# Setup loads in the constants' block, normalisation ahead of the transposes, and the next unit's bias behind the maxima of steps 8 and 13

**Trace summary.** The page is one execution under the profiler, slowest core; times in us unless marked ns, Lnnn a source line. Parts: engine busy times, 40 slices in busy tenths (PEclk is TensorE's granted clock), DMA queues, the critical chain, the costliest instruction groups (busy, mean ns, idle before and its releaser), DMA issues. The chain is left out here.

```text
span 2049.5 us, 39646 instructions
## 1 busy us (share of the span) xinstructions
PE 1828.5 (89%) x14976; PEld 1296.7 (63%) x14976; DVE 1522.5 (74%) x2913; ACT 1216.8 (59%) x2016; POOL 956.0 (47%) x946
## 2 busy tenths in 40 slices
PE   3289999999999998679999999899999989688758
PEld 3246666666666665357888877777777778544544
DVE  3378878788787875677888878899999878555345
ACT  0166566666666563257777867678788868422312
POOL 1148668576676765246777756743333330000000
PEclk7599999999999999779999989999999999789979
DMA  1311000000100000576555544444444435033622
GB/s 54 78 30 30 15 15 15 15 15 16 30 15 15 1 1 1 139 98 154 132 131 139 138 88 114 115 114 103 109 104 102 104 97 123 2 107 86 162 75 84
DMA packets 86120, 152.03 MB, mean 74 GB/s; under 512 B 26696, under 2 KB 62808, under 8 KB 81196
## 3 DMA queue, kind: packets, MB, share of 16 engines
q1 hardware_dynamic: 81606, 130.49, 25.9%
q10 hardware_dynamic: 4326, 19.02, 3.7%
HBM read 121.58 MB, written 27.91 MB: 73 GB/s over the span
## 5 line engine op out<-in xcount | busy, mean ns | idle before, releaser
L1053 DVE CUSTOM_DVE_ANT_0 attn_prob<-attn_score,heads_bias 100x1444 f32<-100x1444 f32 x256 | 424.4, 1658 | 112.4 <-PE attn_score L847 109.5
L976 ACT ACTIVATE attn_prob<-attn_prob,attn_nmax 100x1444 f32<-100x1444 f32 x256 | 383.9, 1500 | 108.1 <-DVE attn_nmax L1053 99.9
L1371 POOL TENSOR_TENSOR attn_acc<-attn_acc,attn_z 121x400 f32<-121x400 f32 (+2 forms) x352 | 366.4, 1041 | 66.8 <-ACT attn_z L1535 19.7
L857 PEld LDWEIGHTS attn_ring<-k_ident,attn_prob 100*121 100x121 f32 (+1 forms) x3072 | 371.6, 189 | 26.8 <-issue 3.3
L857 PE MATMUL attn_ring<-k_ident,attn_prob 100*121 100x100 f32 (+1 forms) x3072 | 371.1, 271 | 0.6
L1528 ACT ACTIVATE attn_z<-attn_score,attn_bias 121x400 f32<-121x400 f32 (+2 forms) x416 | 246.4, 593 | 205.9 <-PE attn_score L1409 203.1
L1409 PE MATMUL attn_score<-attn_Q,attn_kT 128*121 128x400 f32 (+2 forms) x832 | 349.3, 503 | 3.4 <-DVE attn_rm L1597 3.2
L1420 PE MATMUL attn_av<-attn_z,attn_V 121*128 121x400 f32 (+2 forms) x832 | 351.7, 508 | 0.0
L1597 DVE SCALAR_TENSOR_TENSOR attn_rm<-attn_score,attn_bias,attn_rm 121x400 f32<-121x400 f32 (+2 forms) x384 | 242.2, 631 | 124.5 <-ACT attn_z L1528 121.7
L969 ACT COPY attn_pT<-attn_ring 121x400 f32<-121x400 f32 x428 | 207.5, 490 | 101.9 <-PE attn_ring L857 90.2
L788 POOL TENSOR_TENSOR attn_pT<-attn_pT,heads_GT 121x400 f32<-121x400 f32 x201 | 206.2, 1041 | 129.3 <-ACT attn_pT L969 128.6
(11 more groups left out here) (417 smaller groups left out, 2414.4 us busy)
## 6 DMA issues: line engine op xcount, KB each, us to landing
heads_stack<-keyparts SPq DMA_DIRECT2D x192, 270.8 KB
keyparts<-heads_kparts SPq DMA_DIRECT2D x16, 1083.0 KB, 5.7
ffn_G<-gates SPq DMA_DIRECT2D x64, 200.0 KB, 3.5
heads_keys<-ctxT ACTq DMA_DIRECT2D x14, 722.0 KB, 10.4
ctxT<-attn_ctxT SPq DMA_DIRECT2D x8, 722.0 KB, 3.3
attn_kT<-ctxT SPq DMA_DIRECT2D x8, 722.0 KB, 9.9
attn_ctx<-in_ctx SPq DMA_DIRECT2D x8, 665.5 KB
attn_V<-in_ctx SPq DMA_DIRECT2D x8, 665.5 KB
```

Source lines behind the costliest of these rows:

```text
L857: i_ = nc.tensor.transpose(ps[0:kc, x * T:(x + 1) * T], prob[:, s % NP, c0:c0 + kc], ident[0:T, 0:T])
L976: nc.scalar.activation(p, p, ACT.Exp, bias=nmax[:, n % 2, h_:h_ + 1], scale=-1.0, accum_out=den[:, n % 2, h_:h_ + 1]).then_inc(prob_ready, 1)
L1053: v.tensor_tensor_reduce(prob[:, s % NP, :], s_ps[0:T, 0:S2], bias[n % 2][:], 1.0, FLT_MAX, ALU.add, ALU.min, nmax[:, n % 2, h_:h_ + 1]).t ...
L1371: nc.gpsimd.tensor_tensor(a[0:kc, :], a[0:kc, :], zz[0:kc, c, :], ALU.add).then_inc(summed, 1)
```

**Starting point.**

| | us |
|---|---|
| median of the runs | 2049.07 |
| the profiled execution, its own time | 2051.22 |
| its span | 2049.5 |
| TensorE / VectorE / ScalarE / GpSimd busy | 1828.5 / 1522.5 / 1216.8 / 956.0 |
| TensorE busy in 0 to 57 us | 21.10 |
| TensorE busy in 57 to 75 us | 0.37 |
| TensorE busy in 130 to 740 us (attention of layer 0) | 606.59 of 610.00 |
| TensorE / VectorE busy in 850 to 1260 us (layer 1) | 383.26 / 327.48 of 410.00 |
| TensorE / VectorE busy in 1300 to 1690 us (mostly layer 2) | 368.48 / 345.10 of 390.00 |
| mean granted TensorE clock, share of full speed, over 0 to 57 / 57 to 75 / 75 to 100 / 100 to 130 us | 0.73 / 0.50 / 0.55 / 0.89 |

**Reference program.**

```python
# layer 0: queries from x, keys and values from [norm(context) ; norm(norm(x))*g2+b2], 16 heads, softmax
x = x + tanh(g_xattn[0]) * attention0(x, context, latents, mask_BxS2_bk0)
x = x + tanh(g_ffn[0]) * experts0(x)
# layer 1: 16 heads of 8, per batch entry; the mask is an int32 matrix of 100 x 1444
s = q1 @ k1.T * scale + (mask_BxSxS2_ik1[b] - 1) * 1e9;  p = softmax(s) * fside_BxSxS2_0[b]
# layer 2: the same shape, the bias is a matrix of 100 x 1444 less a pad flag times the largest float
s = q2 @ k2.T * scale + fside_SxS2_0 - mask_BxS2_bf0[b] * FLT_MAX;  p = softmax(s)
# layer 3: attention in one head, and experts
```

**Change tried.** The first block also issues x, the weights, the key mask and the first context; normalisation comes second and waits for x alone; the loads of later layers are issued in the attention's block behind the second context's. The pad scaling of the bias is a function of its own, at step 9 behind the maximum of step 8; the rest is at step 13 behind the maximum of step 13.

```diff
-def constants(nc, K, ins):
+def constants(nc, K, ins, first_loads, zero, zeroed):
...
                 sp.dma_start(K["gate"][:, 4:8], bcast_rows(ins["g_ffn"], P, 4)).then_inc(ld, 16)
+                first_loads(sp)
...
+                nc.vector.memset(zero, 0.0).then_inc(zeroed, 1)
                 for name in ("ident", "hm", "lt4", "lt8", "tri", "ones"):
...
-def normalise(nc, K, name, XN, XT, affine=None, side="left", loads=None):
+def normalise(nc, K, name, XN, XT, affine=None, side="left", loads=None, ready=None):
...
+                if ready:
+                    dve.wait_ge(*ready)
...
+    def scale_pad(self, pool, n):
+
+        pool.wait_ge(self.ld_mask, (n + 1) * 16)
+        self.nc.gpsimd.tensor_scalar(self.bias[n % 2][:], self.pad[:], FLT_MAX, None, ALU.mult).then_inc(self.pad_scaled, 1)
+
     def build_bias(self, pool, n):
...
-        pool.wait_ge(self.ld_mask, (n + 1) * 16)
         if n < B:
+            pool.wait_ge(self.ld_mask, (n + 1) * 16)
             i_ = g.tensor_scalar(b, b.bitcast(I32), -NEG_MASK, NEG_MASK, ALU.mult, ALU.add)
...
-            g.tensor_scalar(b, self.pad[:], FLT_MAX, None, ALU.mult).then_inc(self.pad_scaled, 1)
             pool.wait_ge(self.pad_scaled, n - B + 1)
             i_ = g.tensor_tensor(b, b, self.Gp[:], ALU.subtract)
...
-                            if h_ == 12:
-                                if n:
-
-                                    pool.wait_ge(max_ready, n * H)
+
+
+                            if h_ == 9 and n + 1 >= B:
+                                pool.wait_ge(max_ready, n * H + 9)
+                                self.scale_pad(pool, n + 1)
+                            if h_ == 13:
+                                pool.wait_ge(max_ready, n * H + 14)
                                 self.build_bias(pool, n + 1)
...
-                sp.dma_start(keep[:], ins["mask_BxS2_bk0"]).then_inc(ld_mask, 16)
-                sp.wait_ge(zeroed, 1)
-                load(0)
                 for n in range(B):
...
-                        load(n + 1)
+                        load_context(sp, ins, n + 1, cn, ld_ctx)
+                    if n == 0:
+                        for x in later:
+                            x.load(sp)
...
+            def first_loads(sp):
+                sp.dma_start(K["X"][:], ins["x"].rearrange("b t d -> t b d")).then_inc(x_loaded, 16)
+                for to, src in loads:
+                    sp.dma_start(to, src).then_inc(w_loaded, 16)
+                sp.dma_start(W["keep"][:], ins["mask_BxS2_bk0"]).then_inc(W["ld_mask"], 16)
+                sp.wait_ge(zeroed, 1)
+                load_context(sp, ins, 0, W["ctx"], W["ld_ctx"])
+
+            constants(nc, K, ins, first_loads, W["ctx"][96:KC, NC_CTX - 1, :], zeroed)
+            normalise(nc, K, "ln0a", W["lat"], W["latT"], affine=(ins["L0_xattn_g2"], ins["L0_xattn_b2"]),
+                      ready=(x_loaded, 16))
...
+            transposes(nc, K, "L0t", jobs, before=(w_loaded, 16 * len(loads)))
             fold_heads(nc, K, W, wqT, wkT, wvT, wout)
-        normalise(nc, K, "ln0a", W["lat"], W["latT"], affine=(ins["L0_xattn_g2"], ins["L0_xattn_b2"]))
...
-        begin_loads(nc, [feed1, W1, W2, feed, attention3])
-        attention0(nc, K, W, ins, ctxT_dram, W1, W2, feed1)
+        attention0(nc, K, W, ins, ctxT_dram, W1, W2, feed1, [feed1, W1, W2, feed, attention3])
...
-        constants(nc, K, ins)
-        load(nc, "x", [(K["X"][:], ins["x"].rearrange("b t d -> t b d"))])
```

More of the change, by code:

```diff
@@ L1224, with attention0 @@
           {0: (0, 1), 1: (1, 2), 2: (2, 4), 3: (4, 6), 9: (6, 7), 10: (7, 9), 11: (9, 11), 12: (11, 12)}]
-def attention0(nc, K, W, ins, ctxT_dram, W1, W2, feed1):
+def attention0(nc, K, W, ins, ctxT_dram, W1, W2, feed1, later):
     ident, X, gate = K["ident"], K["X"], K["gate"][0:T, 0:1]
@@ L1287, in attention0 @@
         Y = [sb(f"Y{i}", [P, GT4]) for i in range(2)]
-        cn, stage = sb("ctx", [KC, NC_CTX, D]), sb("ctxT", [P, S2])
+        cn, stage = W["ctx"], sb("ctxT", [P, S2])
         st, mv, rs = sb("st", [KC, NC_CTX, 6]), sb("mv", [KC, NC_CTX, 2]), sb("rs", [KC, NC_CTX])
-        keep, keepf = sb("keep", [B, S2], U8), sb("keepf", [B, S2])
-        MB, ones, marks = sb("bias", [KC, NCH0, B]), sb("ones", [KC, 2]), sb("marks", [1, 2])
+        keep, keepf = W["keep"], sb("keepf", [B, S2])
+        MB, ones, marks = sb("bias", [KC, NCH0, B]), sb("ones", [KC, 2]), sb("marks", [1, 1])
         s_ps, r_ps = s_.banks("score", R0), s_.banks("ring", 2)
         m_ps, av_ps = s_.banks("max", 1)[0], s_.banks("av", 2)
-        ready, zeroed, cleared = sem("ready"), sem("zeroed"), sem("cleared")
-        ld_ctx, ld_mask, stored = sem("ctx_loaded"), sem("mask_loaded"), sem("ctxT_stored")
+        ready, cleared = sem("ready"), sem("cleared")
+        ld_ctx, ld_mask, stored = W["ld_ctx"], W["ld_mask"], sem("ctxT_stored")
         keep_ready = sem("keep_ready")
@@ L1658, in _ @@
                     v.memset(t[:], 0.0).then_inc(cleared, 1)
-                v.memset(cn[96:KC, NC_CTX - 1, :], 0.0).then_inc(cleared, 1)
                 for t in z:
@@ L1663, in _ @@
                 v.memset(MB[:, NC_CTX, :], 0.0).then_inc(cleared, 1)
-                dve.wait_ge(cleared, 8)
-                v.memset(marks[:, 0:1], 0.0).then_inc(zeroed, 1)
+                dve.wait_ge(cleared, 7)
                 dve.wait_ge(ld_mask, 16)
                 v.tensor_copy(keepf[:], keep[:]).then_inc(keep_ready, 1)
-                v.memset(marks[:, 1:2], 0.0).then_inc(ready, 1)
+                v.memset(marks[:], 0.0).then_inc(ready, 1)
                 for c in range(NC_CTX):
@@ L2220, in down, with load_context @@
         return self.rawd[:].rearrange("p c d -> p (c d)")
[L2223 to L2229, removed]
+def load_context(sp, ins, n, to, loaded):
+    m = (NC_CTX - 1) * KC
+    sp.dma_start(to[:, 0:NC_CTX - 1, :], ins["ctx_1024"][n, 0:m, :].rearrange("(c p) d -> p c d", p=KC)).then_inc(loaded, 16)
+    sp.dma_start(to[0:LAST, NC_CTX - 1, :], ins["ctx_1024"][n, m:S2, :]).then_inc(loaded, 16)
 def layer0_attention(nc, K, ins, ctxT_dram, feed, W1, W2, feed1, attention3):
@@ L2234, in layer0_attention @@
         W = {"qk": s.sb("qk", [P, NH, D]), "vo": s.sb("vo", [P, NH, D]), "g1": s.sb("g1", [P, D]),
-             "b1": s.sb("b1", [P, D]), "lat": s.sb("lat", [T, B, D]), "latT": s.sb("latT", [P, B * T])}
+             "b1": s.sb("b1", [P, D]), "lat": s.sb("lat", [T, B, D]), "latT": s.sb("latT", [P, B * T]),
+             "ctx": s.sb("ctx", [KC, NC_CTX, D]), "keep": s.sb("keep", [B, S2], U8),
+             "ld_ctx": s.sem("ctx_loaded"), "ld_mask": s.sem("mask_loaded")}
+        x_loaded, w_loaded, zeroed = s.sem("x_loaded"), s.sem("weights_loaded"), s.sem("zeroed")
         with Scope(nc, "L0w") as w:
@@ L2238, in layer0_attention @@
             wqT, wkT, wvT = w.sb("wqT", [P, 8, D]), w.sb("wkT", [P, 8, D]), w.sb("wvT", [P, 8, D])
+            loads = [(wkv[:], ins["L0_xattn_Wkv"]), (wq[:], ins["L0_xattn_Wq"]),
+                     (wout[:], ins["L0_xattn_Wout"].rearrange("(n p) d -> p n d", p=P)),
+                     (W["g1"][:], bcast_rows(ins["L0_xattn_g1"], P, D)), (W["b1"][:], bcast_rows(ins["L0_xattn_b1"], P, D))]
+            def first_loads(sp):
[8 more added lines that the diff above has]
+                      ready=(x_loaded, 16))
             jobs = []
```

**Estimate beforehand.** Behind a serial setup, TensorE was taken to bound the first attention, so setup gains reach the end: 2049.07 - 37.7 (setup) - 3 (bias) = 2008.4 us; with about 1.5 us allowed for later x and clock, forecast 2010, range 2003 to 2019.

**Outcome.** The changed kernel took 1999.73 us, the median of four runs from 1999.37 to 2003.06; the kernel before took 2048.44 beside them.

The account below looks back on a forecast made before the run.

Parts of the forecast that it names:

- The setup as a serial chain: Setup ahead of the first attention: first statistics at 52.8 in place of 90.44, 37.7 us less, all passed to the end.
- normalisation (18.3 us): Setup term: normalisation takes 18.3 us as before, now directly behind x's landing.
- transposes and fold (22.4): Setup term: transposes and fold follow normalisation and take 22.35 us, the weights having landed meanwhile.
- preparation: Last setup term: VectorE prepares for 5.1 us, with the context long there.
- the start of the normalisation: Setup term: x, issued near 1.7 us, lands at 6.4, say 7, and normalisation follows.
- Unit 8's bias: In front of unit 8: a VectorE addition of 3.23 us beside GpSimd scaling shortens, some 3 us less, part possibly returning.
- Units 9 and on begin their scaling at about the same moment as before: Bias of units 9 and on: pad scaling keeps about its moment, and no large wait stands there.
- The bias part: Moved bias work on GpSimd: some 3 us less in all, counted in front of unit 8 only.
- The clock: TensorE's granted clock, with its own history in the setup: about 1.5 us allowed for it and x landing later.
- The way to the slower side: Postponed loads delay second and third contexts; half clock for another group of heads costs over 40 us, near 2060; slower 0.01.

**Why the prediction was right in direction and too small.**

**What made the kernel 48.7 us faster.** Two parts that add up. The new setup alone took the time from 2048.7 to 2015.9 us. The new places of the bias work alone took it to 2031.0 us, because in units 5, 6 and 14 GpSimd's long instructions no longer run beside small VectorE operations whose operands all lie in SBUF: a subtraction that took 3.35 us there takes 0.29.

**The setup as a serial chain: right in kind, one term mis-sized.** The forecast was that the chain gives back its whole gain, since TensorE limits the stage behind it. It does: the attention's first statistics came 32.2 us earlier, unit 0 of the next attentions 31.2 us earlier, and the setup alone gave 32.8 us. Of its terms, normalisation (18.3 us) and transposes and fold (22.4) came out as added up, and preparation at 4.7 us for 5.1. The failing term was the start of the normalisation, put at 7 us and measured at 12.81. I had asked when x lands. What counted was when the block ends, and it ended when SyncE had issued everything that had been put into it; two of these issues took 2.82 and 4.12 us, while most took 0.3 to 0.6. With the context's issue moved to the next block the normalisation started at 7.92, though the kernel's time did not show a gain (1999.2 us). So the setup gave 5 us less than the 37.7 forecast.

**Unit 8's bias: wrong in sign for that unit.** The forecast took 3 us off at step 12 of unit 7, in front of unit 8, and allowed that part might come back where the earlier scaling meets other work. Step 12 was mended, from 6.65 to 4.92 us. But step 10 went from 3.89 to 8.50 us, because a VectorE tensor_scalar of 0.3 to 0.9 us took 4.53 us beside the 3.91 us scaling, and a TensorE clock at half for 20.5 us followed. The unit became 5.2 us longer. With this scaling alone moved to step 13, the unit took 56.5 us in place of 66.7 and the kernel 1990.7 in place of 1999.7.

**"Units 9 and on begin their scaling at about the same moment as before": the failing step for the missing gain, together with one left out.** It holds for the biases of units 9 to 13, whose scaling was at step 8 of the unit ahead in both kernels, before behind small GpSimd work there. In unit 13 it moved from step 7 to step 8, and the unit's length stayed at 51.3 us. It fails in unit 14, where the scaling for unit 15 ran at step 5 and GpSimd worked for 7.1 us almost without a gap, beside the splitting of the next queries. A cast took 3.16 us and a subtraction 3.33, which take 0.20 and 0.26 after. That step fell from 9.00 to 2.97 us, the unit by 8.1. And units 5 and 6, with the same small operations at step 12 as unit 7, weren't counted at all, though the bias work there, a single instruction of 1.4 us, was followed by two weightings of 1.0 us without a gap: a subtraction in unit 5 and a multiplication in unit 6 were held for 3.35 us each. The two units gave 4.6 and 11.0 us in the traces. The bias part was forecast at 3 us and gave 17.7, and the trace of before held the sign of it: the same 100 x 128 subtraction, which the forecast calls an addition, had durations from 0.29 to 3.35 us.

**The clock.** I set 1.5 us aside for it and for a later landing of x, as a loss. It went the other way. At each of these stalls (TensorE idle for 3.16, 2.80 and 3.01 us at step 12 of units 5, 6 and 7 and for 5.38 in unit 14 before, for 5.77 in unit 7 after) a stretch at half clock began in the idle time or within 2 us of its end. The stall itself is thus only a part of its price: in unit 6, step 12 gave 3.1 us of the 11.0 and the steps behind it 2.2. The other 5.7 came from steps 4 to 6, whose half clock had no long idle time right before it; it went away with the new bias alone, with the new setup alone only 3.2 us of it did, and how the bias's old place caused it isn't shown. TensorE's busy time in units 5 to 7, for the same instructions, was 173.6 us before, 165.4 after, and 158.8 us with the last stall removed.

**The way to the slower side** was postponed loads that hold up the next contexts. It did not come: the first of the next attentions kept 31.2 of the 32.2 us that the setup gave. Its price of over 40 us for one more group of heads at half clock has no row behind it: two groups' updates of x stand at 167.5 and 189.1 us in the trace of before, 21.6 us apart, so one more group at half clock would cost about 21.6 us, an estimate.

On the mechanism, the Trainium skill, page "SBUF — State Buffer", section "Who interferes with whom", says that a copy, cast or tensor_scalar in a two-port mode, and an instruction with two inputs in SBUF beside a GpSimd instruction that reads SBUF, contend with GpSimd, and that the later one blocks. The traces agree on which are held: the cast (3.16 us for 0.20), the tensor_scalar (4.53) and the subtraction and multiplication with both inputs in SBUF (3.35 for 0.29) were; not held was the maximum, which takes one input from PSUM and took at most 1.66 us in all 256 places. Whether the cast and the tensor_scalar ran in a two-port mode no trace shows. By the page the later one waits until the first finishes; here the subtraction ended only behind three GpSimd instructions on end, 1.44 + 2.01 us, and the measurement decides.

**What to carry to other kernels.**

Look in a trace for operations of one shape whose durations differ by a factor, and lay the other engines' rows beside the long ones: a VectorE operation with all its operands in SBUF that shares time with long GpSimd work pays with its critical path for work that has slack. Place such GpSimd work by a wait on a maximum or another mark in the step, where VectorE reads from PSUM, and check each unit apart, since an engine with nothing left to wait for runs ahead to a place where it wasn't meant to be. In a program of blocks, ask of a transfer not only when it lands but when its issuing engine leaves the block, and put the issues that nobody in the block needs into a later one.

**What the runs showed of the hardware that was not expected.**

A small VectorE operation was held across several GpSimd instructions in a row: 3.35 us beside one of 1.44 us and two that took 2.01 us together, alike with the old setup and the new one, though in unit 7 of the changed kernel the held tensor_scalar ended at 1258.64 us, with about two of the four weightings that followed the scaling still to come.

Issuing a transfer from SyncE in the setup took 0.3 to 0.6 us for most, but 2.82 us for one row spread over 128 partitions and 4.06 to 4.40 us for the first context's last part, both issued behind the weights' loads. The same row took 0.58 us in the kernel before, and the same part of the second context, in the attention, 0.71 us; the load issued right behind that one took 4.45. What sets these times isn't shown.

Each idle time of TensorE of 2.8 to 5.8 us in units 5 to 14 came with a stretch at half clock, but a stretch of 13.7 us came without one. Moving one GpSimd instruction of 3.91 us was enough to keep the clock at 1.00 for 167 us, where it had been 0.94.
